# Ten row tiles moved from the prologue into the first batch, clearing in sixteen transfers, W2 table read three batches later

**Trace summary.** How to read it: one execution, slowest core, us unless ns; L and a number is a source line. 1 busy time by engine, 2 the same in 40 slices (tenths; PEclk the granted TensorE clock), 3 DMA queues, 4 the chain that set the end, 5 groups by cost and what they waited for, 6 DMA issues and landing times. The chain is left out here.

```text
span 1406.8 us, 22955 instructions
## 1 busy us (share of the span) xinstructions
PE 1231.4 (88%) x8307; PEld 649.5 (46%) x8307; DVE 872.5 (62%) x1371; ACT 708.5 (50%) x1490; POOL 528.7 (38%) x864
## 2 busy tenths in 40 slices
PE   5799998997999999999989999998878999577777
PEld 4233353353435434433543543353235656366676
DVE  5776675876777676777767777767232333245663
ACT  3066654655555565555556556655603444233442
POOL 3313111351424234242424414333616665565550
PEclk9589999999999999999999999999998999779998
DMA  3872572753255054233505515240309988443440
GB/s 112 104 240 58 113 199 98 136 106 128 37 66 140 1 68 90 84 49 54 140 1 71 110 61 67 37 124 1 136 30 351 275 246 262 145 119 107 135 139 31
DMA packets 125329, 157.17 MB, mean 112 GB/s; under 512 B 13249, under 2 KB 105889, under 8 KB 124705
## 3 DMA queue, kind: packets, MB, share of 16 engines
q1 hardware_dynamic: 115184, 129.47, 38.1%
q0 software_dynamic: 9216, 25.18, 6.4%
q10 hardware_dynamic: 816, 1.05, 0.2%
HBM read 59.31 MB, written 58.33 MB: 84 GB/s over the span
## 5 line engine op out<-in xcount | busy, mean ns | idle before, releaser
L661 ACT ACTIVATE shared<-ps_a 128x512 f32<-128x512 f32 (+1 forms) x1020 | 459.1, 520 | 248.1 <-PE ps_a L1064 242.8
L782 DVE TENSOR_REDUCE rowmax<-ps_d 128x1 f32<-128x640 f32 (+3 forms) x512 | 507.4, 1019 | 115.8 <-PE ps_d L1045 109.6
L1064 PE MATMUL ps_a<-qs,ks 98*128 98x512 bf16 (+1 forms) x1020 | 287.7, 356 | 12.7 <-ACT shared L661 6.1
L1042 PE MATMUL ps_d<-ks,qs 96*128 96x512 bf16 x512 | 208.8, 408 | 47.3 <-DVE rowmax L782 29.9
L1082 PE MATMUL ps_o<-shared,v_sb 128*17 128x512 f32 (+3 forms) x2048 | 235.2, 529 | 6.9 <-ACT pv_sb L717 4.7
L1064 PEld LDWEIGHTS ps_a<-qs,ks 98*128 98x128 bf16 x1020 | 79.0, 99 | 216.2 <-ACT shared L661 130.1
L1044 PE MATMUL ps_d<-ks,qs 96*128 96x128 bf16 (+3 forms) x512 | 161.0, 315 | 0.0
L594 POOL TENSOR_TENSOR carrier_p<-half 128x1 f32<-128x1 f32 x128 | 25.8, 201 | 327.4 <-ACT shared L661 327.4
L1045 PE MATMUL ps_d<-maskb,identb 128*128 128x128 bf16 x512 | 117.2, 229 | 0.0
L1560 POOL DMA_INDIRECT rows<-sorted_out,place x96 | 90.8, 946 | 67.5 <-DVE v L321 33.7
L1420 DVE COPY o_out<-ps 128x512 f32<-128x512 f32 (+1 forms) x71 | 48.8, 688 | 104.6 <-PE ps L1472 97.8
(11 more groups left out here) (172 smaller groups left out, 1645.5 us busy)
## 6 DMA issues: line engine op xcount, KB each, us to landing
ks<-work SPq DMA_DIRECT2D x192, 128.0 KB, 4.6
sorted_in<-zeros SPq DMA_DIRECT2D x8, 2304.0 KB, 11.1
y_in<-sorted_in SPq DMA_DIRECT2D x70, 256.0 KB, 4.2
sorted_out<-o_out SPq DMA_DIRECT2D x70, 256.0 KB, 4.3
qs<-work SPq DMA_DIRECT2D x192, 64.0 KB, 4.4
work<-in_x_dram SPq DMA_DIRECT2D x8, 512.0 KB, 6.1
ctx_in<-in_ctx_dram SPq DMA_DIRECT2D x8, 512.0 KB, 6.5
res<-in_x_dram SPq DMA_DIRECT2D x8, 512.0 KB, 5.5
```

Source lines behind the costliest of these rows:

```text
L661: act.activation(probs[:, u % 3, h, c:N], a_slot(own, ("e", u, h))[:, c:N], ACT.Exp, scale=SCALE1).then_inc(a_done, 1)
L782: dve.tensor_reduce(rowmax[:, h // HG, t, h % HG:h % HG + 1], s[:, 0:N + P * (t + 1)], AX.X, ALU.max, negate=True).then_inc(d_done, 1)
L1042: pe.matmul(s[:, 0:N], q, ks[0:SK, h, 0:N], start=True, stop=True)
L1064: pe.matmul(s[:, c:N], ks[0:SK + 2, HG * g + h, tiles(jt)], qs[0:SK + 2, HG * g + h, c:N], start=True, stop=True).then_inc(a_full, 1)
```

**Timings so far.**

| What | Before |
|---|---|
| Median of 3 runs | 1409.95 us (1407.97 to 1410.48) |
| Profiled execution, and its span | 1408.57 us, 1406.8 us |
| TensorE, VectorE, ScalarE, GpSimd busy | 88%, 62%, 50%, 38% |
| Granted TensorE clock, 40 to 75 us / 75 to 80 us / 80 to 90 us | 0.50 / 0.69 / 1.00 |
| TensorE busy, 80 to 90 / 90 to 100 / 100 to 120 us | 9.95 / 8.71 / 17.81 us |
| TensorE busy, 315 to 340 / 440 to 465 us | 19.70 / 23.86 us |
| Row maximum on VectorE (x512), mean of one | 1019 ns |
| Clear of `sorted_in` (x8), 2304 KB, median from issue to landing | 11.1 us |

**Reference program.**

```python
x = x + xattn(layernorm(x), ctx, Wq, Wkv, Wout, bout)      # 16 heads, softmax over 512 + 512 keys
# fff: a 4-level tree picks one of 16 leaves per row; w1[leaf], relu, w2[leaf]
q, k, v = fff_q(y), fff_k(y), fff_v(y)                      # y = layernorm(x)
x = x + softmax(q @ k.T / 16) @ v
```

**Patch.** The prologue takes 18 row tiles; the other ten are spread over the first 15 units of batch 0. The clears are 16 of half the size, 8 in each of batches 0 and 1, two of them moved behind the transfers of the maxima and the last behind the store of the batch. The W2 table's load moves from the end of batch 1 to the end of batch 4.

```diff
-CLEARS = 8
+CLEARS = 16
...
-LEAD = 28
+LEAD, FIRST_LEAD = 28, 18
 S_PER_UNIT = (3, 2, 2, 2, 2, 2, 1, 1)
+S_FIRST = (4, 4, 3, 3, 3, 2, 2, 2, 3, 2, 2, 2, 2, 3, 2)
...
-def unit_tiles(u, more):
+def unit_tiles(u, where):
+    more = where in ("first", "batch")
+    if where == "first" and u < len(S_FIRST):
+        return row_tiles(FIRST_LEAD + sum(S_FIRST[:u]), S_FIRST[u], more)
     return row_tiles(LEAD + sum(S_PER_UNIT) * (u // JT) + sum(S_PER_UNIT[:u % JT]), S_PER_UNIT[u % JT], more)
...
                     load(x_in, rows_of(x, b + 1), x_loaded)
-                    clear(4 * b)
+                    clear(8 * b)
                     sp.wait_ge(pv_done, UNITS * b + 1)
                     load(ctx_in[:, :, :], rows_of(ctx, b + 1), ctx_loaded)
-                    clear(4 * b + 1)
+                    clear(8 * b + 1)
                     max_rows(at, 1)
-                    clear(4 * b + 2)
+                    clear(8 * b + 2)
                     max_rows(at, 2)
+                    clear(8 * b + 3)
...
                     stack(0)
-                    clear(4 * b + 3)
+                    clear(8 * b + 4)
                     sp.wait_ge(pv_done, UNITS * b + 2 * JT)
                     stack(1)
                     max_rows(at, 3)
+                    clear(8 * b + 5)
...
                     stack(2)
                     max_rows(at, 0)
+                    clear(8 * b + 6)
                     sp.wait_ge(pv_done, UNITS * b + 4 * JT)
                     stack(3)
                     store(at)
                     load_residual(b + 1)
-                    if b == 1:
+                    clear(8 * b + 7)
+                    if b == 4:
                         load(flat(w2q[:, :, :]), w2_tables[0], w2q_loaded)
...
-                for n in range(LEAD):
+                for n in range(FIRST_LEAD):
                     row_max(at0, (0, n))
...
-                for n in range(LEAD):
+                for n in range(FIRST_LEAD):
                     row_scores(at0, (0, n))
```

More of the change, by code:

```diff
@@ L99, in uses_d @@
     for u in range(UNITS):
-        s = [("s",) + n for n in unit_tiles(u, more)]
+        s = [("s",) + n for n in unit_tiles(u, where)]
         keys += s[:1]
@@ L145, in chain_steps @@
     for u in range(UNITS):
-        here = unit_tiles(u, more)
+        here = unit_tiles(u, where)
         for n in here[:1]:
@@ L201, in wait_free @@
             engine.wait_ge(emptied, self.count(at, key) - self.slots)
-RING_D = Ring(2, FRONT + [("s", 0, n) for n in range(LEAD)], uses_d(True, "first"), uses_d(True, "batch"),
+RING_D = Ring(2, FRONT + [("s", 0, n) for n in range(FIRST_LEAD)], uses_d(True, "first"), uses_d(True, "batch"),
               uses_d(False, "last"), route_uses(ROUTES["tail"].d))
@@ L952, in attention @@
                             split_bias(BIAS_AT.index(u))
-                        here = unit_tiles(u, more)
+                        here = unit_tiles(u, at[0])
                         for tile in here[:1]:
@@ L1183, in attention @@
                     for u in range(UNITS):
-                        tiles_here = unit_tiles(u, more)
+                        tiles_here = unit_tiles(u, at[0])
                         for k in range(2):
```

**Predicted.** TensorE was taken to bound batches 0 to 2; prologue -1, clears -4, table +4.5 and last clear +6.5 gave +6 us, less something for idle engines catching up: +4 us, so 1414 us, range 1403 to 1421 us.

**After the run.** Change in run time: +1.3%.

The changed kernel takes 1427.38 us (median of 4 runs, 1424.42 to 1432.35) against 1409.72 us (4 runs, 1407.97 to 1410.48) before: ratio 1.0131, 95% interval 1.0098 to 1.0164, so 17.7 us slower. The profiled execution took 1432.35 us, the slowest of the four, with a span of 1430.6 us; its batches therefore add up to more than the median's difference.

What follows compares the result with a forecast made beforehand.

Steps and rivals of the forecast that it cites:

- The scatters that wait for the last clear: Start of batch 2: batch 1's twelve scatters start only when the last clear lands, delaying rstd; batch 2 loses some 6.5 us.
- The traffic of that clear ahead of x: Behind the batch's store: the sum held no term for the late clear delaying x, only one for the scatters' wait.
- the clears as a gain of 4 us: TensorE waits twice, 6.0 us in all, for maxima queued behind 2304 KB clears; half-sized clears take away about 4 us.
- The moved tiles: Prologue and batch 0: scores start 6.6 us earlier, ten tiles cost 5 us or more inside first units; net 1 us won.
- The table: End of batch 4: the W2 load delays the next batch's x, so batch 5 pays some 4.5 us.
- Something for the idle engines catching up: Whole sum: idle engines catching up take something off the +6 us, leaving +4 us.

**Why the prediction had the side and not the size.**

The forecast was 1414 us, 4 us slower than before; the kernel took 1427.38 us, 17.7 us slower. The main cause of the loss is the place of the last clear in batches 0 and 1, behind the batch's store and ahead of the next batch's x. With that one transfer issued earlier, and everything else as in the changed kernel, the kernel took 1407.43 us, 1.0003 of the time before, where the changed kernel takes 1.0131 of it. The clears alone cost about 8 us (1416.89 us); most of the rest comes from the moved table, which costs batch 5 its price while batch 2, held by the late clear, cannot use the relief.

- **The scatters that wait for the last clear: forecast rightly.** The prediction said that the twelve scatters of batch 1 could only start when the last clear landed, that GpSimd's `rstd` and causal selection would queue behind them, and that batch 2 would lose 6.5 us. Batch 2 went from 128.29 to 136.32 us, 8.0 us; before, the W2 table had lengthened it already, and with the last clear issued earlier (and the table moved) it took 120.40 us. GpSimd was idle for 25.59 us until that clear landed, and TensorE waited 9.9 us for GpSimd. The clear had landed 10.6 us after the store, not 7 as estimated, and `rstd` came 25.7 us after it, not 22.
- **The traffic of that clear ahead of x: the step that failed.** The prediction took the clears as a gain of 4 us, since half-sized ones no longer delay the maxima, and saw in the late clear only a wait; what the clear does to x stood at nothing in the sum. The waits for maxima did fall, from 6.0 to 1.1 us over batches 0 and 1. But the late clear is on the queue ahead of the next batch's x, twice. With the last clear issued earlier and a transfer of the same 1152 KB, for which nobody waits, put in its old place, batch 1 took 127.36 us against 122.71 us without that transfer, batch 2 127.34 against 120.40 us, and the kernel 1417.94 us. In the changed kernel batch 1, where a wait of 3.2 us was to shrink, became 3.8 us longer: VectorE, which had found x ready before, waited 2.96 us for it, and TensorE's waits for VectorE's maxima came to 6.8 us, against 2.7 us with the last clear issued earlier, at the same mean granted clock of 0.97. VectorE's first work on x in batch 1, before and after:

```profile
201.16 1.40 DVE L326 BATCH_NORM_STATS2 st<-work 128x6 f32<-128x256 f32 x4
...
207.08 1.41 DVE L330 BATCH_NORM_STATS2 st<-work 128x6 f32<-128x256 f32 x4 [2.96 <-DMA work<-in_x_dram]
```

  For the W2 table, whose 2048 KB stand ahead of x, the prediction had priced just this delay; it did not do so for the clear, which is in the same place. The Trainium skill says in "DMA: Bandwidth & Descriptors", section "Two DMAs through the same engine are not ordered", that within one queue of a DMA engine descriptors start in order. The trace agrees as far as it goes: x, needed at once, came 2.96 us late behind the clear. No run shows whether the order in the queue or the load on the DMA engines held it.
- **The moved tiles: mis-sized, and harmless.** The scores start at 63.48 us, close to the forecast of 64.2 us, but the ten tiles cost in the batch all that the start won (7.3 us in the changed kernel): with the prologue alone changed, the scores start at 63.00 us and batch 0 took 192.99 us against 192.96 us, and the kernel 1409.16 us against 1408.66 us. The forecast was a cost of 5 us or more, and a win of 1 us.
- **The table: right as a move, too small as a price.** It was forecast to cost batch 5 some 4.5 us, and no gain in batch 2 was put into the sum. Batch 5 went from 119.98 to 126.41 us, 6.4 us. Moved alone, the table gives batch 2 back 8.2 us and takes 7.7 us from batch 5. In the changed kernel batch 2 cannot use the relief, because the scatters end later than x lands in either case: in the changed kernel with the table put back to the end of batch 1, batch 2 takes 136.23 us, no more than without it, and batch 5 takes 121.60 us instead of 126.41 us.
- **"Something for the idle engines catching up": wrong in sign.** The prediction took 2 us off for this. The traces show no catching up, and TensorE's stall cost more than its own length: in the 10 us in which it worked 1.25 us the granted clock was 0.50 of 2.4 GHz, the lower of its two levels, and over the 10 us behind it averaged 0.78. Over batch 2 the mean granted clock was 0.92, and TensorE's busy time about 115.3 us, against 0.99 and 112.3 us for the same work in the kernel with the last clear issued earlier.

Two smaller differences between the traces go with the clock and not with the change. Batch 7 has the same code in all eight kernels, and its length follows the mean granted clock there: 97.81 us at 0.98, 98.31 us (before) at 0.97, 100.04 and 100.20 us at 0.95, 101.15 to 101.23 us at 0.93, and 102.45 us (after) at 0.92. Of the 2.9 us by which batch 0 is longer, the moment at which the clock first rises explains part: from 0.50 to 1.00 between 74 and 75 us in the changed kernel, but between 69 and 70 us in the one with the table put back, whose code is the same up to the end of batch 1, and there batch 0 took 193.99 us instead of 195.83 us. Why the clock rises earlier in one execution than in another stays open, and so does the rest of the 2.9 us.

**What to carry to other kernels.**

When a transfer moves to another place in a queue, price it twice: by who waits for it, and by what stands behind it; here each was worth some 10 us (9.0 us in batch 2 for the wait, 11.6 us over batches 1 and 2 for the traffic). Keep background transfers away from the seam between two batches, where the next inputs are loaded: there the clear cost 17.7 us in the whole change, and issued a stretch earlier it cost nothing that the medians show. Before a cost is moved off a stretch, look whether that stretch has a longer wait in parallel: the table was free where it had been, behind the scatters' wait, and cost 4.8 to 6.4 us where it was put.

**What the runs showed of the hardware.**

A transfer for which nobody waits cost 11.6 us over two batches by standing ahead of 512 KB that were needed. Waits of TensorE of about 13 us in batch 2 went with about 3 us more busy time for the same work (115.3 against 112.3 us), as the granted clock went from 1.00 to 0.50 and back. The length of batch 7, the same code in every kernel, ran from 97.81 to 102.45 us as its mean granted clock went from 0.98 to 0.92. And the time of the kernel before itself spreads from 1400.08 to 1416.44 us over the runs beside the experiments, where the first comparison showed 1407.97 to 1410.48 us; differences of 3 us between single traces prove little here.
